# Regrouping the last table quads, taking raw tiles after them, and moving three loads in a graph attention kernel

### What is the reference?

```python
h = jnp.maximum(_layernorm(x, axis=-1), 0.0)
h_src = (h @ W_src.T).reshape(n, H, D)
h_dst = (h @ W_dst.T).reshape(n, H, D)
e = leaky_relu(e_src[src] + e_dst[dst])
a = edge_softmax(e, dst, n)
h_neigh = segment_sum(a[:, :, None] * h_src[src], dst, n)
h_edge = (edge @ W_edge.T).reshape(-1, H, D)
e2 = leaky_relu(e_edge + e_dst[dst])
h_edge_agg = segment_sum(edge_softmax(e2, dst, n)[:, :, None] * h_edge, dst, n)
x = x + h_dst + h_neigh + h_edge_agg
```

### What was edited?

- Mean, variance and root are taken together for the last three table quads (10 to 12), for raw quad 13 alone, and then for pairs (14, 15), (16, 17) and for 18. Before, the groups were (10, 11), (12, 13), (14, 15) and so on.
- On ScalarE, quad 12's table rows are copied out ahead of any work on raw quads; on TensorE, quad 12 is projected before quad 13 is turned.
- GpSimd normalizes no raw tiles: VectorE and ScalarE take two of each raw quad's four.
- The edges of chunk 0 (1,024 KB) with its runs (192 KB), and three lists of indices, are issued after the store of table quad 7 instead of after the last one.
- The load of `line` (392.5 KB) moves from the start to after the filling of `out`, near the third chunk.
- `rel` is computed on VectorE before the last raw quad's normalization instead of after it.

```diff
-        together = [[0], [1]] + [list(range(b, min(b + 2, len(quads_all)))) for b in range(2, len(quads_all), 2)]
+        first_raw = table_quads
+        table_groups = [[0], [1]] + [[b, b + 1] for b in range(2, first_raw - 3, 2)] + [list(range(first_raw - 3, first_raw))]
+        raw_groups = [[first_raw]] + [list(range(b, min(b + 2, len(quads_all)))) for b in range(first_raw + 1, len(quads_all), 2)]
+        together = table_groups + raw_groups
...
-            if b < table_quads or b >= table_quads + 3:
-                shares = {"v": (0, 1), "a": (2, 3), "g": ()}
-            else:
-                shares = {"v": (0,), "a": (1,), "g": (2, 3)}
-            return [j for j in shares[who] if j < len(quads_all[b])]
+            return [j for j in {"v": (0, 1), "a": (2, 3)}[who] if j < len(quads_all[b])]
...
-            sp.dma_start(line[:, :], dst_line).then_inc(S["marks_in"], 16)
...
-            load(0, 0, 0)
-            for c in range(BUFS + 2):
-                if not raw_tiles(c):
-                    load_idx(c, c % BUFS)
+                if b == len(quad) - 6:
+                    load(0, 0, 0)
+                    for c in range(BUFS + 2):
+                        if not raw_tiles(c):
+                            load_idx(c, c % BUFS)
...
                     sp.wait_ge(S["fill_out"], 16 * (len(fills) + 1))
+                    sp.dma_start(line[:, :], dst_line).then_inc(S["line_in"], 16)
...
             for b in range(1, len(quads_all)):
+                if b == first_raw:
+                    node_project(b - 1)
                 node_turn(b)
...
-                node_project(b - 1)
+                if b != first_raw:
+                    node_project(b - 1)
...
-            for b in range(len(quads_all)):
-                if b + 1 < len(quads_all):
-                    node_center(b + 1)
-                    g = group_of[b + 1]
-                    if b + 1 == together[g][-1] and g + 1 < len(together):
-                        node_std(g + 1)
+            for b in range(first_raw):
+                if b + 1 < first_raw:
+                    node_next(b + 1)
                 node_relu(b)
                 if b:
                     node_rows(b - 1)
+            node_rows(first_raw - 1)
+            node_next(first_raw)
+            for b in range(first_raw, len(quads_all)):
+                if b + 1 < len(quads_all):
+                    node_next(b + 1)
+                node_relu(b)
+                if b > first_raw:
+                    node_rows(b - 1)
             node_rows(len(quads_all) - 1)
...
-            node_group(len(together) - 1)
...
+            first_marks()
+            node_group(len(together) - 1)
```

More of the change, by code:

```diff
@@ L218, in gnn_program @@
             ident_zero ident_done iota_done consts_done zero_done eps_set w_turned w_ready w_step
-            node_bn node_mv std_ready inv_ready shift_ready normed_v normed_a normed_g n_turned ht_ready n_proj node_rows b_proj
+            node_bn node_mv std_ready inv_ready shift_ready normed_v normed_a n_turned ht_ready n_proj node_rows b_proj
             parts_step parts_ready base_added table_out base_out fill_out
@@ L224, in gnn_program @@
             weights_ready rescale_ready diag_ready factors_ready wt_ready msg_ready
-            agg_done agg_out carried final_link half_result result_ready windows_out part_link part_ready quarter_ready
+            agg_done agg_out carried final_link half_result result_ready windows_out part_link part_ready line_in quarter_ready
             any_fill any_in any_ids any_fetched any_turned any_z any_zt any_spread any_logits any_below any_exps
@@ L297, in gnn_program @@
         table_quads = len(quad)
-        together = [[0], [1]] + [list(range(b, min(b + 2, len(quads_all)))) for b in range(2, len(quads_all), 2)]
+        first_raw = table_quads
+        table_groups = [[0], [1]] + [[b, b + 1] for b in range(2, first_raw - 3, 2)] + [list(range(first_raw - 3, first_raw))]
+        raw_groups = [[first_raw]] + [list(range(b, min(b + 2, len(quads_all)))) for b in range(first_raw + 1, len(quads_all), 2)]
+        together = table_groups + raw_groups
+        assert [b for some in together for b in some] == list(range(len(quads_all)))
         group_of = {b: g for g, some in enumerate(together) for b in some}
@@ L413, in _ @@
                 sp.dma_start(table_tiles[:, part, :], rows_out[:, part, :]).then_inc(S["table_out"], 16)
-            load(0, 0, 0)
-            for c in range(BUFS + 2):
-                if not raw_tiles(c):
-                    load_idx(c, c % BUFS)
+                if b == len(quad) - 6:
[3 more added lines that the diff above has]
+                            load_idx(c, c % BUFS)
             sp.wait_ge(S["table_out"], 16 * (len(quad) + 1))
-            sp.wait_ge(S["marks_in"], 16 * 9)
+            sp.wait_ge(S["marks_in"], 16 * 8)
             load_windows(0, 0, 0)
@@ L540, in _ @@
                         raw_gather(c * TILES + k)
[L542 to L549, removed]
             g_.wait_ge(S["table_out"], 16 * (len(quad) + 1))
@@ L601, in node_turn @@
                 some = quads_all[b]
-                for who in "vag":
+                for who in "va":
                     if mine(who, b):
@@ L836, in node_rows, with node_next @@
                                    ).then_inc(S["node_rows"], len(two))
-            for b in range(len(quads_all)):
-                if b + 1 < len(quads_all):
-                    node_center(b + 1)
-                    g = group_of[b + 1]
-                    if b + 1 == together[g][-1] and g + 1 < len(together):
-                        node_std(g + 1)
+            def node_next(b):
+                node_center(b)
+                g = group_of[b]
+                if b == together[g][-1] and g + 1 < len(together):
+                    node_std(g + 1)
+            for b in range(first_raw):
+                if b + 1 < first_raw:
+                    node_next(b + 1)
                 node_relu(b)
                 if b:
+                    node_rows(b - 1)
[6 more added lines that the diff above has]
+                if b > first_raw:
                     node_rows(b - 1)
@@ L996, in _ @@
                 node_group(g - 1)
-            node_group(len(together) - 1)
             def first_marks():
-                v.wait_ge(S["marks_in"], 16 * 9)
+                v.wait_ge(S["marks_in"], 16 * 8)
                 v.tensor_tensor(rel[:, :].rearrange("p (u t) -> p u t", t=HALF),
@@ L1004, in first_marks @@
                                 bc(hm_i[:, 0, :], 2, HALF), ALU.subtract).then_inc(S["rel_ready"], 1)
-                v.wait_ge(S["consts_done"], 10)
-                v.wait_ge(S["rel_ready"], 1)
+            first_marks()
+            node_group(len(together) - 1)
             def carry_marks():
@@ L1020, in order_check @@
             def order_check():
+                v.wait_ge(S["line_in"], 16)
                 v.tensor_tensor(line_steps[:, :], line[:, 1:tiles + 1], line[:, 0:tiles], ALU.subtract
@@ L1269, in node_base @@
                 v.tensor_tensor(part, agg_ps[b % 2][:, 0:len(some) * P], part, ALU.add).then_inc(S["base_added"], 1)
-            first_marks()
+            v.wait_ge(S["consts_done"], 10)
+            v.wait_ge(S["rel_ready"], 1)
             v.wait_ge(S["table_out"], 16 * (len(quad) + 1))
```

### Where does the old version spend its time?

One profiled execution on the slowest core, in us unless ns is written; L12 is line 12 of the kernel. 1 busy time (PEld: TensorE's weight loads), 2 busy tenths in 40 slices (PEclk: granted clock), 3 DMA queues, 4 the chain that ended last, 5 costly groups with the idle time before them and its releaser, 6 DMA issues.

```text
span 1014.4 us, 21888 instructions
## 1 busy us (share of the span) xinstructions
PE 894.2 (88%) x5608; PEld 748.5 (74%) x5608; DVE 796.4 (79%) x2177; ACT 347.5 (34%) x793; POOL 747.4 (74%) x797
## 2 busy tenths in 40 slices
PE   5889899999999988888998899889898988898897
PEld 4787777787877777766776777677677867776686
DVE  7787788888888777867787777777677867777886
ACT  6942233343323323322342333233322322332231
POOL 6777777777777777777777777777777777777770
PEclk9999999999999999999999999999989999999999
DMA  9769454454544444543454454345444544444430
GB/s 260 235 187 323 140 160 133 122 170 117 168 122 135 154 118 125 165 117 115 133 157 116 117 155 135 115 120 161 126 115 127 164 117 117 141 149 115 119 77 20
DMA packets 116188, 143.67 MB, mean 142 GB/s; under 512 B 39872, under 2 KB 97104, under 8 KB 109888
## 3 DMA queue, kind: packets, MB, share of 16 engines
q1 hardware_dynamic: 90704, 88.99, 27.6%
q0 software_dynamic: 25024, 54.35, 20.8%
q10 hardware_dynamic: 432, 0.00, 0.0%
HBM read 126.80 MB, written 16.46 MB: 141 GB/s over the span
## 4 chain that ended last, share of the span: by engine, by line
POOL 50%; issue 19%; PE 16%; DVE 9%; SPq 2%; DMA 1%; ACT 1%; POOLq 0%; DVEq 0%; ACTq 0%
POOL rows L560 48%; PE proj_ps L657 6%; PE agg_ps L708 6%; POOL rows L531 2%; PE turn_ps L645 1%; SPq L432 1%; SPq L431 1%; PE agg_ps L718 1%; DVE msg L1133 1%; DVE msg L1130 1%; DVE wt_ps L1214 1%; DVE run_max L1215 1%; PE agg_ps L628 1%; DVE wt_ps L1181 1%; DVE run_max L1182 1%
## 5 line engine op out<-in xcount | busy, mean ns | idle before, releaser
L560 POOL DMA_INDIRECT rows<-table,idx x758 | 717.7, 947 | 232.0 <-issue 229.8
L708 PE MATMUL agg_ps<-msg,hot_memory 128*128 128x264 f32 x1564 | 412.9, 404 | 0.6 <-DVE xn L1269 0.6
L708 PEld LDWEIGHTS agg_ps<-msg,hot_memory 128*128 128x128 f32 x1564 | 291.5, 199 | 43.7 <-DVE xn L1269 0.8
L657 PE MATMUL proj_ps<-w_edge_t,xe 128*128 128x132 f32 x1564 | 271.2, 310 | 0.2 <-ACT turned L853 0.2
L657 PEld LDWEIGHTS proj_ps<-w_edge_t,xe 128*128 128x128 f32 x1564 | 239.9, 191 | 12.8 <-ACT turned L853 0.5
L853 ACT ACTIVATE turned<-turn_ps 128x512 bf16<-128x512 f32 x196 | 116.7, 596 | 352.2 <-PE turn_ps L645 343.7
L865 ACT ACTIVATE he<-proj_ps 128x432 f32<-128x432 f32 (+1 forms) x293 | 138.6, 490 | 104.4 <-PE proj_ps L658 104.3
L658 PE MATMUL proj_ps<-window,turned 128*128 128x12 bf16 x782 | 133.7, 171 | 0.0
L645 PE MATMUL turn_ps<-ident,hot_memory 128*128 128x128 f32 x782 | 126.2, 285 | 0.0
L1041 DVE TENSOR_TENSOR hot_memory<-wt_ps,rel 128x1024 f32<-128x1024 f32 x98 | 118.9, 1215 | 0.1
L1133 DVE TENSOR_TENSOR msg<-he,wt_ps 128x1024 f32<-128x1024 f32 (+1 forms) x100 | 118.8, 1188 | 0.0
(11 more groups left out here) (137 smaller groups left out, 854.6 us busy)
## 6 DMA issues: line engine op xcount, KB each, us to landing
xe<-edge SPq DMA_DIRECT2D x49, 1024.0 KB
rows<-table,idx POOLq DMA_INDIRECT x758
runs<-dst_runs SPq DMA_DIRECT2D x49, 192.0 KB
base_rows<-base SPq DMA_DIRECT2D x98, 64.0 KB
out<-result SPq DMA_DIRECT2D x94, 64.0 KB
table<-hot_memory SPq DMA_DIRECT2D x12, 272.0 KB
base<-xn SPq DMA_DIRECT2D x3, 1024.0 KB, 10.6
out<-xn SPq DMA_DIRECT2D x3, 1024.0 KB
```

What stands on the lines that cost most here:

```text
L560: g_.indirect_dma_start(out=rows[0:held, q, t, :], out_offset=None, in_=table[:, :], in_offset=bass.IndirectOffsetOnAxis(ap=idx[0:held, id ...
L657: pe.matmul(proj_ps[n % 2][:, o:o + ROW], xe[:, q, t, :], w_edge_t[:, :], start=True, stop=True)
L708: pe.matmul(agg_ps[s][:, 0:G * GC], hot[:, q, t, :], msg[:, t, :, :].rearrange("p g k -> p (g k)"), start=(t == s * HALF), stop=False)
```

### How long did it take before?

| | us |
|---|---|
| runs | 1018.24, 1015.26, 1017.70 (median 1017.7) |
| profiled execution, its own time | 1016.27 |
| span of that execution | 1014.4 |
| busy: PE / DVE / POOL / ACT | 894.2 / 796.4 / 747.4 / 347.5 |
| indirect gathers from the table: busy, idle before them | 717.7, 232.0 |
| DMA share, 59 to 100 us | 0.92 (285 GB/s) |
| DMA share, 100 to 280 us | 0.50 (146 GB/s) |

### Did it help?

| | before | after |
|---|---|---|
| median of 8 runs, us | 1015.52 | 1019.16 |
| range, us | 1015.09 to 1018.24 | 1017.84 to 1020.37 |
| profiled execution, its own time / span, us | 1016.27 / 1014.4 | 1020.37 / 1018.5 |
| copy of quad 12's table rows ends | 38.88 | 36.66 |
| first gather from the table | 41.30 | 44.01 |

The account below looks back on a forecast made before the run. The prediction took GpSimd's gathers to set the pace, held by VectorE's messages from the 57th, so the 1.8 us earlier start gains nearly nothing. VectorE's chain moves -0.4: 1017.7 - 0.4 = 1017.3 us, range 1014.2 to 1020.0.

Parts of the forecast that it names:

- GpSimd's gathers set the pace from the first one on: GpSimd, nearly the whole kernel: one gather every 1.25 us from 41.30 to 990 us with hardly any wait.
- quad 12's table rows would be copied out by 37.1 us: ScalarE, end of the table: with raw work taken from between, the copy ends near 37.1 us instead of 38.88.
- the first gather would follow this copy by the same 2.42 us, at about 39.5: GpSimd, after the table's last store: first gather near 39.5 us instead of 41.30, 1.8 us earlier.
- a few tenths: Table stores: the edges of chunk 0, now among them, may take back this much of the 1.8 us gain.
- an earlier start would not be kept, since VectorE's messages hold the gathers: 57th gather, chunk 5: waits 1.8 us longer for the buffer released by chunk 2's first messages; later gathers stand as before.
- the chain of VectorE would move by about -0.4 us: From the raw tiles' end through filling base and out to the messages: moves by -1.5 to +1 us, about -0.4 expected.
- The time: Whole kernel: 1017.3 us; faster by over 0.3% 0.15, within 0.3% 0.75, slower by over 0.3% 0.10.
- The way to slower that was named: Raw stage ends later without GpSimd's help, line load adds DMA traffic near 100 us: +2 to +3, about 1020.5 us.

### Why was the prediction right or wrong?

The main cause of the outcome: the 1.2 MB of edges and runs for chunk 0, issued between the table's stores, keep the DMA engines full (share 1.11 to 1.19 from 36 to 40 us, 0.83 to 0.48 before), and the last table store lands behind them. The first gather from the table starts at 44.01 us instead of 41.30. GpSimd then gathers without a break at 1.25 us each to the end, so the last gather starts 2.56 us later (991.74, not 989.18), and the kernel takes 1.0025 (1.0016 to 1.0035) times as long, about 2.5 us more. With those loads put back behind the stores the ratio to the kernel before was 1.0002 (0.9992 to 1.0011); with their move alone, in the kernel before, it was 1.0020 (1.0010 to 1.0030).

- **That GpSimd's gathers set the pace from the first one on** was right. No gather behind the first waited more than 0.4 us after the change, and in the kernel before, three useless operations on GpSimd ahead of the first gather, which made it 2.45 us late, cost a ratio of 1.0019 (1.0009 to 1.0029).
- **That quad 12's table rows would be copied out by 37.1 us** was right: 36.66.
- **That the first gather would follow this copy by the same 2.42 us, at about 39.5, with "a few tenths" for the edges among the stores: this is the step that failed.** It took 7.35 us, and the gather came at 44.01. The 2.42 us had been read where the DMA engines had room. The edges were priced as a disturbance, not as 1.2 MB that must pass ahead of the last stores. At the 300 GB/s that the DMA engines reached from 38 to 40 us, 1.2 MB is an estimated 4 us; the measured excess is 7.35 - 2.42 = 4.93. Of this, 3.55 us went when the edges, runs and lists were put back behind the stores (first gather at 40.46), and moving them alone in the kernel before cost 2.85 (44.15, not 41.30). Both the size of the loads and the busy share of the engines stood in the profile before. With only the 24 KB of index lists among the stores the gather came at 40.66, so it was the edges and runs and not the extra issues of small lists. The other 1.4 us of the excess is a second miss in the same step: even with all loads behind the stores the gather followed the copy by 3.86 us (36.60 to 40.46) and not by 2.42, while the loads issued right behind shared the DMA engines (share 0.98 from 38 to 40 us). That sharing is the likely reason; no run separates it.
- **That an earlier start would not be kept, since VectorE's messages hold the gathers** was right as a mechanism. With the edges put back behind the stores the gathers started 0.84 us sooner than before the change, the 41st then waited 2.73 us for messages of chunk 1, and the ratio was 1.0002. The prediction used this hold for a start that moves earlier only. It gives no shelter to a start that moves later: the hold before was 0.29 us, and 2.7 us of delay less 0.3 is what was lost.
- **That the chain of VectorE would move by about -0.4 us** is not borne out. At the end of the raw quads the sign is open: where TensorE had its full clock, with only the index lists among the stores, ScalarE's first copy for the edges started at 49.29 us, 0.40 later than before (48.89); where the clock fell, it was 50.31 with the change and 50.56 in the kernel before profiled again, 0.25 earlier. The messages of chunk 2, which the prediction named as the hold, ended at 114.07 with the change and at 113.93 with only the lists among the stores, 1.6 and 1.5 us later than the 112.48 before. But they ended at 112.52 with all loads behind the stores, and in the kernel before at 113.68 with only the loads moved and at 115.08 with only the useless operations, so this spread is not the regrouping's alone. In the changed kernel's own profile the messages would have held the 57th gather until about 114.84 even without the late start, and it came at 115.78. That the edges make the loss rests on the ratios with their place alone changed and not on this profile.
- **The time**, 1017.3 with a range of 1014.2 to 1020.0, leaned to faster by 0.4 us; the measured 1019.16 lies in the range, but the kernel became slower. That the number falls into the range is luck: the range was laid around a median of three runs, 1017.7, where eight runs of the same kernel gave 1015.52. Laid around that, it would have ended at 1017.8. The way to slower that was named, a raw stage that ends later without GpSimd's help, was not the one that decided: with that raw stage kept and only the loads put back, the ratio was 1.0002. The 2.5 us came by the edges, which the prediction had named and priced at a few tenths.

What is not settled: how much of an earlier first gather could be kept if the base rows and the messages came sooner, and whether the parts other than the edges cost up to 1 us (with only the index lists among the stores the ratio was 1.0011, 1.0001 to 1.0020). In one profile of the kernel before TensorE's clock fell at 40 us and its last gather started at 990.38; against that one the changed kernel's is 1.36 us late, not 2.56. The ratio of all runs, about 2.5 us, takes in executions of either kind; how many there are of each is not known.

### What carries over to other kernels?

A transfer that something waits for should not share the DMA engines with a bulk load that nobody needs yet. Divide the load's bytes by the rate of that stage and add it to the landing of the awaited one: that is an upper estimate, here 4 us against 2.85 and 3.55 measured. A landing time read where the engines had room does not hold once they are full. Where one engine issues without a break to the end, a late start is lost but for the first wait on a buffer that it swallows (0.3 us in one profile here, 1.5 in another), and an early start only counts as far as its buffers come free: look for the first wait on a buffer before pricing it.

### What did the runs show of the hardware that was not expected?

- Issues themselves were slower while the engines were full (share 1.11 to 1.19): the last three table stores took SyncE 504, 598 and 2068 ns (shortest, median, longest) to issue after the change, the last two before it 351 and 372 ns. With the loads moved alone the longest took 1279 ns, with them behind the stores 505.
- TensorE's granted clock fell from 1.00 to 0.50 for some three us between 38.9 and 43.5 us in five of seven profiles, the changed kernel's and one of the two of the kernel before among them; 0.50 is the lower of its two levels, 1.2 GHz. Ahead of it TensorE, which had been busy all of 34 to 36 us, or nearly so, had a gap of 1.3 to 1.8 us (1.29 and 0.92 us before 37.52 and 39.06 after the change). Two profiles with gaps like these kept 1.00. A group of four transposes took 1.09 us instead of 0.63, and in these five profiles the first work on edges came 1.4 to 2.1 us later than in the first profile of the kernel before. Timeline of TensorE in the changed kernel:

```profile
37.52 0.63 PE L600 MATMUL turn_ps<-ident,normal 128*128 128x128 f32 x4 [1.29 <-issue]
39.06 1.09 PE L600 MATMUL turn_ps<-ident,normal 128*128 128x128 f32 x4 [0.92 <-DVE normal L975]
```

The Trainium skill, page "TensorE: Matmul & The Clock Gate", Part 1, says that how many matmuls run at the low clock at a kernel's start varies from run to run of one kernel. These traces show such a variation in the middle of one as well: the same kernel shows 1.00 in one profile and 0.57 in another from 40 to 44 us. A late chain in one profile is therefore weak evidence on a change of 1 or 2 us.
